# GpSimd's anchor scatter placed at the end of each step of four frames

## The chip, the cores and the metric

One Trainium2 chip, one core. The metric is the device time of one execution in microseconds. The kernel before took 4107.07 us (median of three runs, 4096.9 to 4112.48).

## The reference

The input x has 16 clips of 16 frames, each frame with one class token and 14 x 14 patches of 768 channels. What is computed, in float32:

```
ph     = patch @ down_w.T + down_b                  # 768 -> 192 channels
delta  = difference of ph to the frame before (0 for frame 0)
local  = LN(1x1(gelu(depthwise 3x3(ph))))
trans  = LN(mlp(1x1(gelu(depthwise 3 over time(delta)))))
idx    = the 8 patches of each frame with the largest mean |delta|
tok    = (ph + delta)[idx]; attention of each anchor rank over the 16 frames; two projections
amap   = LN(zeros with the anchor tokens added at idx)
gw     = softmax over three gates, from the clip's mean |delta| and mean anchor token
fused  = gw0 * local + gw1 * trans + gw2 * amap
out    = patch + fused @ up_w.T + up_b; class token + mean(fused) @ cls_w.T + cls_b
```

The third term is sparse: `amap` is a constant for each channel but at the 8 chosen patches of a frame. So the kernel adds the constant everywhere and then adds `Z` (what the normalised anchor differs from it) at the 8 patches of each frame. This last addition is the scatter.

## The kernel before, in words

The 256 frames are worked on in 64 steps of four frames (two pairs of two frames, 392 columns each). A step is numbered q = 4b + j, with b the clip and j = 0 to 3. Channels 0 to 127 of both pairs lie in slots 0 and 1 of a tile, channels 128 to 191 of the two pairs in the two partition halves of slot 2.

Each engine has its instruction order written out by hand, with semaphores between the engines, and works in a step on several stages of the pipeline at once. In step q:

- TensorE (`step` at L587) projects the frames of q down (`down_big` twice, `down_small`), sums the squares of q-2 over channels by products with ONES (`stats`, L409 to L413, which waits for GpSimd's `sq_summed`), projects the finished frames of k = q-5 up in three pairs of blocks (`up_pair`, L456), and does the 1x1 products, the salience and the MLP of q-1. `up_pair(k, 0)` waits at L465 for `scattered`, that is for the scatter of k = q-5. Next behind it are `up_pair(k, 1)` with the local 1x1 product (`local_whole`, L415, waits for ScalarE's gelu), `salience`, `up_pair(k, 2)`, `hidden` and the rest.
- ScalarE copies and biases out of PSUM, does the gelus and squares (`square_local` L811, `square_transition` L832), and starts the fused frames of q-4 (`weigh`, L852).
- VectorE (`step` at L1349) adds the local term to the fused frames of q-4 (`fuse`, which counts `fused`), does the 18 taps of the 3x3 convolution of q-1 (L1189, L1192) with the two Newton steps of q-2 between them (L1199, L1202), then `residual` 0 (L1228, waits for the second product of the up projection), the deltas, the temporal taps, `topk` and the other five residuals, with `frame_sums` last.
- GpSimd (`step` at L1043) adds the halves of |delta| (`sum_abs`, L983) and of the squares (`sum_squares`, L990; branch 0 is local, branch 1 is the transition), multiplies the transition by its reciprocal deviation (`norm_transition`, L997, L1001), gathers the 32 anchors of q (`gather`, L1024) and scatters the 32 anchors of q-4 (`scatter`, L1027 to L1041). Gather and scatter first load eight indices of a frame into registers (L1007) and then issue eight operations of 128 partitions x 2 elements, four times over. `scatter` waits for `fused`.

The step with j = 0 has an order of its own (`chain_step`), as the attention and the gates of the clip before are threaded through it. There, GpSimd's scatter of the clip's first four frames already stands at the end, behind `sum_squares(q - 1, 1)`. In the steps with j = 2 and 3 the scatter is the first thing of the step, and with j = 1 it stands between `sum_abs` and `sum_squares(q - 1, 0)`.

The fused frames lie in FU, which has two slots, by the parity of j. A slot is written again by `weigh` after `frame_sums` of two steps earlier. SyncE's queue issues every large transfer: the inputs of q+1, and the blocks of the residual with their stores. GpSimd issues none.

The steps run as a hardware loop over clips 1 to 14, with clip 0 ahead of it and clip 15 behind it. Steps with a scatter of this kind (`with_fuse`) are those of clips 1 to 15, so there are 15 of each j.

Of the kernel before, what the change touches and what calls it, by code (L numbers as in the profile page):

```python
# [84 lines left out]
def build(nc, xp, xcls, wdown, w96, wsetup, wcls, w2, aout, v96, v48, v128, consts, out, outcls):  # L85
    ds = bass.ds
    with ExitStack() as ctx:
# [3 lines left out]
        def sem(name):  # L91
            return ctx.enter_context(nc.semaphore(name))
# [104 lines left out]
        abs_summed = sem("abs_summed")  # L197
# [10 lines left out]
        sq_summed = sem("sq_summed")  # L208
# [15 lines left out]
        scattered = sem("scattered")  # L224
# [19 lines left out]
        def hold(eng, semaphore, value):  # L244

            eng.wait_ge(semaphore, value)
            eng.sem_inc(holds, 1)
# [28 lines left out]
        def back(b, j, n):  # L276

            return b + (j - n) // QB, (j - n) % QB

        def number(b, j):  # L280
            return b * QB + j
# [679 lines left out]
        def _(pool):  # L961
# [16 lines left out]
            def sum_abs(q):  # L978
                pool.wait_ge(gathered, q)
                pool.wait_ge(abs_ready, 2 * q + 2)  # L980
                for p in range(2):
                    at = AD[HALF[p], p, :]
                    last = tt(at, at, AD[HALF[p], 2, :], ALU.add)  # L983
                last.then_inc(abs_summed, 1)

            def sum_squares(n, branch):
                pool.wait_ge(sq_ready, 2 * n + (branch + 1))
                for p in range(2):
                    at = SQ[HALF[p], branch, p, :]
                    last = tt(at, at, SQ[HALF[p], branch, 2, :], ALU.add)  # L990
                last.then_inc(sq_summed, 1)

            def norm_transition(n, j):
                pool.wait_ge(newton_c, 2 * n + 4)
                pool.wait_ge(sq_summed, 2 * n + 2)
                at = NRM[:, 1, j, 0:2, :]
                tt(at, at, RY[:, 1, :, :], ALU.mult).then_inc(normed_big, 1)  # L997
                pool.wait_ge(normed_big, n + 1)
                for p in range(2):
                    at = NRM[HALF[p], 1, j, 2, :]  # L1000
                    last = tt(at, at, RY[HALF[p], 1, p, :], ALU.mult)  # L1001
                last.then_inc(normed_trans, 1)

            def tokens(b, j):

                for i in range(4):
                    yield i // 2, i % 2, nc.values_load_multi_w_load_instructions(  # L1007
                        IDX[QUAD * i:QUAD * i + 1, number(b, j) & (2 * QB - 1), :], engines=[pool.engine],
                        min_val=0, max_val=HW - 1)[1]

            def column(p, f, j, r):
                return p * HANC + (2 * j + f) * TOPK + r

            def gather(b, j):
                q = number(b, j)
                pool.wait_ge(topk_step, 3 * q + 3)
                pool.wait_ge(pd_ready, q + 1)
                if j == 0 and not (isinstance(b, int) and b == 0):
                    pool.wait_ge(chain_dve, after("dve", b - 1, "tok"))
                for p, f, frame in tokens(b, j):  # L1020
                    src = PD[:, 0::2, :] if p == 0 else PD[:, 1:3, :]
                    for r, token in enumerate(frame):
                        col = column(p, f, j, r)
                        last = nc.gpsimd.tensor_copy(G[:, :, col:col + 1], src[:, :, ds(token + f * HW, 1)])  # L1024
                last.then_inc(gathered, 1)

            def scatter(b, j):  # L1027
                k = number(b, j)
                for p, f, frame in tokens(b, j):
                    if p + f == 0:  # L1030
                        hold(pool, fused, k + 5)
                    if p == 1 and f == 0:

                        last.then_inc(scattered_a, 1)
                        pool.wait_ge(scattered_a, k + 1)
                    place = FU[:, j & 1, 0::2, :] if p == 0 else FU[:, j & 1, 1:3, :]
                    for r, token in enumerate(frame):
                        col = column(p, f, j, r)
                        at = place[:, :, ds(token + f * HW, 1)]
                        last = tt(at, at, Z[:, :, col:col + 1], ALU.add)  # L1040
                last.then_inc(scattered, 1)  # L1041

            def step(b, j, with_stats=True, with_fuse=True, with_local=True):  # L1043
                q = number(b, j)
                if with_fuse and j > 1:
                    pool.wait_ge(sq_summed, 2 * q - 2)
                    scatter(*back(b, j, 4))
                if with_stats:
                    norm_transition(q - 2, back(b, j, 2)[1])
                sum_abs(q)  # L1050
                if with_fuse and j == 1:
                    pool.wait_ge(abs_summed, q + 1)
                    scatter(*back(b, j, 4))
                    pool.wait_ge(scattered, q - 3)
                if with_local:
                    sum_squares(q - 1, 0)
                    pool.wait_ge(sq_summed, 2 * q - 1)
                else:
                    pool.wait_ge(abs_summed, q + 1)
                gather(b, j)  # L1060
                if with_local:
                    pool.wait_ge(gathered, q + 1)
                    sum_squares(q - 1, 1)

            def chain_step(b, with_a=True):
                q = number(b, 0)
                norm_transition(q - 2, 2)
                if with_a:
                    sum_abs(q)
                sum_squares(q - 1, 0)  # L1070
                if with_a:
                    pool.wait_ge(sq_summed, 2 * q - 1)
                    gather(b, 0)
                    pool.wait_ge(gathered, q + 1)
                sum_squares(q - 1, 1)
                pool.wait_ge(sq_summed, 2 * q)
                scatter(b - 1, 0)

            step(0, 0, False, False, False)
            step(0, 1, False, False)  # L1080
            step(0, 2, True, False)
            step(0, 3, True, False)
            chain_step(1)
# [438 lines left out]
```

## Time and profile before

| what | value |
|---|---|
| median of three runs | 4107.07 us |
| the profiled execution's own time | 4101.56 us |
| its span, first to last instruction | 4099.8 us |
| mean granted TensorE clock | 0.919 of full |
| TensorE matmul busy | 3335.9 us, 81% |
| VectorE busy | 2740.0 us, 67% |
| GpSimd busy | 1808.8 us, 44% |
| ScalarE busy | 1586.8 us, 39% |
| DMA queues' packets, share of 16 engines | 34.4% |

Busy shares are means over all stages. Within the loop the four steps of a clip repeat almost to the tenth of a microsecond, so one clip can be read for all; the clip whose steps begin at 2000.56 us is taken. Rows of a timeline give the start, the length, the engine, the source line, the operation, the operands, how many instructions are merged, and in brackets how long the engine was idle before it and who released it.

### The profile page before, as it was taken

How to read it: one execution, taken by the hardware profiler on the slowest of the kernel's cores; microseconds unless marked ns; L12 is line 12 of the kernel's file. 1: busy time of each engine (PE TensorE's matmuls, PEld its weight loads, DVE VectorE, ACT ScalarE, POOL GpSimd, SP SyncE). 2: the span in 40 equal slices, each digit the busy share in tenths (PEclk: the TensorE clock that was granted, in tenths of full speed). 3: DMA queues.
4: the chain of work that ended last, by engine and by line, in shares of the span. 5: the costliest groups of instructions: out<-in, count | busy, mean ns of one | idle time of the engine just before them, and what ended most of it. 6: DMA issues, size and time to landing. Idle time of an engine off the chain costs nothing.

```text
span 4099.8 us, 61262 instructions
## 1 busy us (share of the span) xinstructions
PE 3335.9 (81%) x13160; PEld 1649.5 (40%) x13160; DVE 2740.0 (67%) x3996; ACT 1586.8 (39%) x2291; POOL 1808.8 (44%) x4691
## 2 busy tenths in 40 slices
PE   6778888887878978888888888888789788888876
PEld 3333434444434434434444344443344344344333
DVE  4767677667676776677676776766767766776654
ACT  3434334334433434334343343343334343443430
POOL 3436254453434535254362544535345352543612
PEclk9989999999999989999899999999999899998988
DMA  4123243342333433234332433423334332343225
GB/s 130 67 76 122 84 142 111 111 142 90 124 110 103 142 111 126 91 131 134 118 118 89 142 107 115 142 81 133 110 103 142 111 119 98 130 135 114 91 87 188
DMA packets 233681, 473.64 MB, mean 116 GB/s; under 512 B 18752, under 2 KB 215680, under 8 KB 216640
## 3 DMA queue, kind: packets, MB, share of 16 engines
q1 hardware_dynamic: 233280, 469.23, 34.4%
q8 instruction: 137, 2.24, 0.2%
q14 instruction: 264, 2.16, 0.2%
HBM read 314.25 MB, written 154.93 MB: 114 GB/s over the span
## 4 chain that ended last, share of the span: by engine, by line
PE 32%; issue 22%; DVE 15%; POOLq 14%; POOL 11%; ACT 3%; DMA 1%; DVEq 1%; SPq 0%; ACTq 0%
POOLq L1007 12%; PE PS L480 5%; PE PS L445 4%; PE PS L491 4%; PE PS L398 3%; POOL G L1024 3%; POOL FU L1040 3%; DVE CVB L1192 3%; PE PS L482 3%; PE PS L421 2%; POOL SQ L990 2%; PE PS L412 2%; DVE TV L1176 2%; PE PS L406 2%; PE PS L449 2%
## 5 line engine op out<-in xcount | busy, mean ns | idle before, releaser
L1040 POOL TENSOR_TENSOR FU<-FU,Z 128x2 f32 x2048 | 686.4, 375 | 474.6 <-issue 438.8
L1024 POOL COPY G<-PD 128x2 f32 x2048 | 383.2, 245 | 775.3 <-issue 775.3
L445 PE MATMUL PS<-FU,W 128*128 128x392 f32 x1536 | 594.8, 522 | 84.5 <-DVE SQ L1199 28.3
L1192 DVE SCALAR_TENSOR_TENSOR CVB<-PHB,VA,CVB 128x826 f32<-128x826 f32 x512 | 609.6, 1191 | 1.9
L398 PE MATMUL PS<-XA,WD 128*128 128x392 f32 x1536 | 550.9, 508 | 25.0 <-issue 24.1
L1228 DVE SCALAR_TENSOR_TENSOR XC<-PS,VP,XC 128x784 f32<-128x784 f32 x384 | 389.6, 1028 | 197.1 <-PE PS L449 169.7
L990 POOL TENSOR_TENSOR SQ<-SQ 64x392 f32<-64x392 f32 x256 | 282.0, 1102 | 351.1 <-ACT SQ L811 285.2
L445 PEld LDWEIGHTS PS<-FU,W 128*128 128x128 f32 x1536 | 286.0, 199 | 353.3 <-issue 86.2
L480 PE MATMUL PS<-TV,W1P 128*128 128x392 f32 x768 | 326.0, 550 | 113.0 <-ACT TV L815 86.3
L421 PE MATMUL PS<-GL,W 128*128 128x392 f32 x256 | 159.4, 767 | 301.2 <-ACT GL L840 301.2
L398 PEld LDWEIGHTS PS<-XA,WD 128*128 128x128 f32 x1536 | 295.2, 196 | 269.1 <-issue 84.2
L821 ACT ACTIVATE H<-PS,VP 128x784 f32<-128x784 f32 x192 | 175.4, 914 | 529.1 <-PE PS L482 529.1
L1192 DVE SCALAR_TENSOR_TENSOR CVS<-PHS,VA,CVS 128x406 f32<-128x406 f32 x512 | 361.8, 707 | 1.8
L412 PE MATMUL PS<-SQ,ONES 128*128 128x392 f32 x512 | 210.3, 547 | 163.4 <-POOL SQ L990 159.8
L1216 DVE SCALAR_TENSOR_TENSOR FU<-NRM,GG,FU 128x784 f32<-128x784 f32 x64 | 74.7, 1167 | 378.8 <-ACT FU L856 378.8
L449 PE MATMUL PS<-FU,W 64*128 64x392 f32 x1536 | 313.8, 517 | 0.0
L983 POOL TENSOR_TENSOR AD<-AD 64x392 f32<-64x392 f32 x128 | 158.3, 1237 | 330.7 <-ACT AD L800 324.9
L491 PE MATMUL PS<-H,W 128*128 128x392 f32 x768 | 278.4, 505 | 0.0
L406 PE MATMUL PS<-XA,WD 128*64 128x392 f32 x1536 | 266.9, 496 | 0.0
L997 POOL TENSOR_TENSOR NRM<-NRM,RY 128x784 f32<-128x784 f32 x64 | 129.1, 2017 | 310.8 <-DVE RY L1202 280.8
L480 PEld LDWEIGHTS PS<-TV,W1P 128*128 128x128 f32 x768 | 138.0, 200 | 263.7 <-issue 157.4
L1199 DVE SCALAR_TENSOR_TENSOR SQ<-PS,EPSC,SQ 128x784 f32<-128x784 f32 x128 | 131.7, 1029 | 149.8 <-ACT SQ L850 148.0
(199 smaller groups left out, 4745.9 us busy)
## 6 DMA issues: line engine op xcount, KB each, us to landing
XA<-xp SPq DMA_DIRECT2D x128, 1176.0 KB, 6.7
XC<-xp SPq DMA_DIRECT2D x384, 392.0 KB, 3.5
out<-XC SPq DMA_DIRECT2D x384, 392.0 KB, 3.7
W<-w SPq DMA_DIRECT2D x1, 1056.0 KB, 6.1
W<-w SPq DMA_DIRECT2D x2, 528.0 KB, 8.7
XA<-xcls SPq DMA_DIRECT2D x1, 768.0 KB, 6.5
outcls<-XA SPq DMA_DIRECT2D x1, 768.0 KB, 3.3
WD<-wdown SPq DMA_DIRECT2D x1, 576.0 KB, 4.0
```

What stands on the lines that cost most here:

```text
L398: last = mm(PS[:, p, 0:PT], WD[:, k, 0:BIG], XA[:, p, k, :], start=(k == 0), stop=(k == KC - 1))
L406: last = mm(PS[HALF[p], 2, 0:PT], WD[:, k, BIG:A], XA[:, p, k, :], start=(k == 0), stop=(k == KC - 1))
L445: mm(PS[:, bank + p, 0:PT], UP[:, 0, 128 * m:128 * m + 128], FU[:, par(k), p, :], start=True, stop=False)
L449: last = mm(PS[:, bank + p, 0:PT], UP[HALF[p], 1, 128 * m:128 * m + 128], FU[HALF[p], par(k), 2, :], start=False, stop=True)
L480: mm(PS[:, bank + p, 0:PT], W1P[:, 0, 128 * m:128 * m + 128], TV[:, p, :], start=True, stop=False)
L491: last = mm(PS[:, p, 0:PT], W2[:, k, 0:BIG], H1[:, k, p, :], start=(k == 0), stop=(k == KH - 1))
L990: last = tt(at, at, SQ[HALF[p], branch, 2, :], ALU.add)
L1007: yield i // 2, i % 2, nc.values_load_multi_w_load_instructions(IDX[QUAD * i:QUAD * i + 1, number(b, j) & (2 * QB - 1), :], engines=[pool. ...
L1024: last = nc.gpsimd.tensor_copy(G[:, :, col:col + 1], src[:, :, ds(token + f * HW, 1)])
L1040: last = tt(at, at, Z[:, :, col:col + 1], ALU.add)
L1192: tap = stt(out=dst, in0=src, scalar=LDW[:, h, k:k + 1], in1=dst, op0=ALU.mult, op1=ALU.add)
L1228: stt(out=XC[:, slot, :, :], in0=banks(bank, 2), scalar=VP[:, KH + m:KH + m + 1], in1=XC[:, slot, :, :], op0=ALU.add, op1=ALU.add).then_in ...
```

## The change

In the steps with j = 1, 2 and 3, GpSimd's scatter of q-4 is issued last, behind `sum_squares(q - 1, 1)`, with one wait for GpSimd's own `sq_summed` between them. The two old places, with their waits for GpSimd's own semaphores, are gone. `chain_step`, the tail of the kernel and all other engines' orders stay.

```diff
             def step(b, j, with_stats=True, with_fuse=True, with_local=True):
                 q = number(b, j)
-                if with_fuse and j > 1:
-                    pool.wait_ge(sq_summed, 2 * q - 2)
-                    scatter(*back(b, j, 4))
                 if with_stats:
                     norm_transition(q - 2, back(b, j, 2)[1])
                 sum_abs(q)
-                if with_fuse and j == 1:
-                    pool.wait_ge(abs_summed, q + 1)
-                    scatter(*back(b, j, 4))
-                    pool.wait_ge(scattered, q - 3)
                 if with_local:
                     sum_squares(q - 1, 0)
                     pool.wait_ge(sq_summed, 2 * q - 1)
@@
                 if with_local:
                     pool.wait_ge(gathered, q + 1)
                     sum_squares(q - 1, 1)
+                if with_fuse:
+                    pool.wait_ge(sq_summed, 2 * q)
+                    scatter(*back(b, j, 4))
```

## Rows read from the trace of the kernel before

**Rows 1.** The page: busy time, share of the span and instructions, by engine.

```profile
PE 3335.9 (81%) x13160; PEld 1649.5 (40%) x13160; DVE 2740.0 (67%) x3996; ACT 1586.8 (39%) x2291; POOL 1808.8 (44%) x4691
```

**Rows 2.** Windows, the steps j = 1, 2, 3, 0; columns PE, PEld, DVE, ACT, POOL, clock, DMA.

```profile
2000.56:2055.14 54.58, 48.12 (x174) 23.30 (x174) 39.56 (x52) 20.11 (x30) 28.18 (x79) 0.94 0.52 171
2055.14:2115.80 60.66, 48.33 (x176) 23.04 (x174) 38.90 (x51) 23.33 (x33) 34.49 (x89) 0.92 0.37 120
2115.80:2167.91 52.11, 47.40 (x177) 22.88 (x175) 39.42 (x52) 23.03 (x33) 31.50 (x73) 0.97 0.42 140
2167.91:2249.29 81.38, 62.60 (x300) 33.02 (x299) 52.60 (x93) 32.54 (x47) 18.81 (x51) 0.90 0.19 65
```

**Rows 3.** Timeline of PE, steps j = 2, 3 and the chain step.

```profile
2070.60 2.98 PE L412 MATMUL PS<-SQ,ONES 128*128 128x392 f32 x4 [9.92 <-POOL SQ L990]
...
2130.64 2.90 PE L445 MATMUL PS<-FU,W 128*128 128x392 f32 x8
...
2139.15 2.39 PE L421 MATMUL PS<-GL,W 128*128 128x392 f32 x4 [4.10 <-ACT GL L840]
...
2188.24 1.58 PE L445 MATMUL PS<-FU,W 128*128 128x392 f32 x4 [1.74 <-DVE SQ L1199]
...
2200.00 2.98 PE L421 MATMUL PS<-GL,W 128*128 128x392 f32 x4 [9.32 <-ACT GL L840]
```

**Rows 4.** Waits over 13 clips of the loop, 503.78 to 3742.98 us: total, times, longest.

```profile
POOL NRM L997 <- DVE RY L1202: 221.9, 13, 17.1
...
PE PS L412 <- POOL SQ L990: 129.0, 13, 9.9
```

**Rows 5.** Timeline of POOL, steps j = 1, 2, 3 and the chain step.

```profile
2030.16 2.11 POOL L983 TENSOR_TENSOR AD<-AD 64x392 f32<-64x392 f32 x2 [7.48 <-ACT AD L800]
...
2048.89 2.08 POOL L990 TENSOR_TENSOR SQ<-SQ 64x392 f32<-64x392 f32 x2 [0.18 <-POOL FU L1040]
...
2067.95 2.59 POOL L990 TENSOR_TENSOR SQ<-SQ 64x392 f32<-64x392 f32 x2 [0.17 <-POOL G L1024]
...
2117.87 2.72 POOL L990 TENSOR_TENSOR SQ<-SQ 64x392 f32<-64x392 f32 x2 [0.69 <-ACT SQ L832]
...
2131.19 9.40 POOL L1040 TENSOR_TENSOR FU<-FU,Z 128x2 f32 x16 [0.80 <-POOL FU L1040]
...
2152.16 2.08 POOL L990 TENSOR_TENSOR SQ<-SQ 64x392 f32<-64x392 f32 x2 [4.39 <-ACT SQ L811]
...
2169.97 2.32 POOL L990 TENSOR_TENSOR SQ<-SQ 64x392 f32<-64x392 f32 x2 [0.76 <-ACT SQ L832]
2189.36 2.08 POOL L997 TENSOR_TENSOR NRM<-NRM,RY 128x784 f32<-128x784 f32 x1 [17.07 <-DVE RY L1202]
```

**Rows 6.** Timeline of ACT: the squares of local and transition, step j = 1 and after.

```profile
2038.15 1.17 ACT L811 ACTIVATE SQ<-NRM 128x1176 f32<-128x1176 f32 x1
...
2055.88 1.18 ACT L832 ACTIVATE SQ<-NRM 128x1176 f32<-128x1176 f32 x1
```

**Rows 7.** Timeline of DVE: indices of step j = 1, first residual of step j = 3.

```profile
2040.44 0.17 DVE L1244 COPY IDX<-IDN 128x8 uint32 x1 [0.23 <-DVE IDN L1242]
...
2138.08 1.03 DVE L1228 SCALAR_TENSOR_TENSOR XC<-PS,VP,XC 128x784 f32<-128x784 f32 x1
```

**Rows 8.** Timeline of POOL in two short windows, 2135 to 2137 and 2139 to 2141.

```profile
2134.54 3.13 POOL L1040 TENSOR_TENSOR FU<-FU,Z 128x2 f32 x4
...
2138.93 1.66 POOL L1040 TENSOR_TENSOR FU<-FU,Z 128x2 f32 x2
```

**Rows 9.** Windows: clip 15's step j = 1, and two stretches from `up_pair(k, 0)` on.

```profile
3742.98:3799.52 56.54, 48.63 (x177) 23.43 (x175) 38.34 (x54) 20.08 (x30) 30.68 (x71) 0.91 0.52 171
3765.31:3799.52 34.21, 33.73 (x119) 15.79 (x119) 17.24 (x27) 11.18 (x17) 15.64 (x39) 0.91 0.44 142
2082.29:2115.80 33.51, 31.10 (x120) 14.42 (x118) 21.54 (x29) 12.64 (x20) 16.57 (x48) 1.00 0.66 217
```

**Rows 10.** Timeline of PE, step j = 1 of clip 15.

```profile
3765.31 5.60 PE L445 MATMUL PS<-FU,W 128*128 128x392 f32 x8 [7.43 <-POOL FU L1040]
```

## The prediction, made before the changed kernel ran

> **What bounds the kernel now.** I read the page's busy line first: TensorE is busy for 81% of the span, no other engine for more than 67% [rows 1]. So TensorE's order sets the pace, and what counts is where it stands still. The windows by step say how long each step is from TensorE's first product to that of the next: 54.6, 60.7, 52.1 and 81.4 us for j = 1, 2, 3 and the chain step, 248.7 us in all [rows 2]. Steps 2 and 3 do the same products and differ by 8.6 us. The timeline of TensorE shows why: in step 2 it stands for 9.92 us at the `stats` of the transition, released by GpSimd's `sum_squares`; in step 3 it passes there and only stands for 4.10 us at L421, for the gelu behind VectorE's taps [rows 3]. The table of waits has the first of these once in each of 13 clips, 129.0 us together [rows 4]. Last, the timeline of GpSimd: it is late there because in step 1 the scatter stands between `sum_abs` (done at 2032.27) and `sum_squares` 0 (2048.89), and pushes the gather and `sum_squares` 1 (2067.95) behind itself. Before the chain step's `norm_transition` it waits for 17.07 us with nothing to do [rows 5].
>
> **What the change moves.** GpSimd's cyclic order is nearly the same as before: behind `sum_squares` 1 of steps 1 and 2 there already was a scatter, the next step's. It now is the scatter of one step earlier. New is that none stands in the middle of step 1, and that one stands behind step 3, where GpSimd was idle. Operations, register loads and DMAs are the same in number; GpSimd issues no DMA, and no queue is passed. The added wait is for a semaphore that GpSimd has itself just raised; the chain step has it in the same place, and no work but the scatter is queued behind it, so I cost it at nothing. What changes is the time at which `scattered` is counted. TensorE's `up_pair(k, 0)` of steps 2 and 3 and the first `up_one` of the chain step used a scatter done about a step earlier; now they use the one that GpSimd starts when TensorE is already in that step.
>
> **Step 1: nothing.** Its own first `up_pair` uses the chain step's scatter, which stays. GpSimd is free at 2032.27, so `sum_squares` 0 starts when ScalarE's square ends, 2039.3 [rows 6], and ends at 2041.4; the indices are there at 2040.6 [rows 7]. In step 3, which has no scatter in its middle, the gather took from 2154.24 to 2169.21, 15.0 us [rows 5]. So it would end at 2056.4, before ScalarE's square of the transition (2057.06) [rows 6], and `sum_squares` 1 would start with that, as in step 3. The 9.92 us at `stats` go.
>
> **Steps 2 and 3: a new stall at `up_pair(k, 0)`.** Both now have step 3's pattern, whose TensorE starts at 2115.80 [rows 2]. On this scale `sum_squares` 1 ends at 2120.59, that is +4.79, and the scatter behind it ends at 2140.59, +24.79, 20.0 us [rows 5]. TensorE wants `up_pair(k, 0)` at 2130.64, +14.84 [rows 3]. So it will stand there for nearly 10 us, twice a clip, where before it stood once.
>
> How long is the scatter in its new place? It runs at the same phase as the old one, beside the same taps of VectorE. In that stretch four of its operations take 3.13 us [rows 8], while the second half as a whole is 16 operations in 9.40 us [rows 5]. At 3.13 us for four, some nine are through when the taps end and VectorE's residual 0 begins, at 2138.1 [rows 7]. The last two start at 2138.93 and take 1.66 us [rows 8]. That leaves five in about 0.8 us, 0.15 us each, beside a VectorE operation that reads PSUM, and one slow one at the very end, beside the deltas. After the change VectorE has to wait for `up_pair(k, 0)` before residual 0, so it is idle from 2138.1 on, and the slow last operation should be a quick one: the end is 2139.3, +23.5. The lower bound is the taps' end with all of it through, +22.5, the upper one the old +24.8. I take +23.5.
>
> The Trainium skill, page "SBUF — State Buffer", section "Who interferes with whom", says that a VectorE instruction with two SBUF inputs contends with a GpSimd instruction that reads SBUF, and one with at most one SBUF input doesn't. By that rule the last operation is indeed freed, and the sum is the 40 us below; taking the old 20.0 us as it stands would give 80 us.
>
> What follows such a stall is in the trace once. In clip 15's step 1 the chain step's scatter came late, and TensorE stood for 7.43 us at just this place; the eight products then took 5.60 us [rows 10] where step 3 needs 2.90 [rows 3], and the granted clock of that step is 0.91 against 0.97 [rows 2, 9]. From there to the next step it is 34.21 us [rows 9], with the gelu's wait gone. Without the clock's loss, in step 2, it is 33.5 us [rows 9]. I take 34.2, since the stall here is longer still.
>
> A step is then 23.5 + 34.2 = 57.7 us. Step 2 falls by 3.0, step 3 rises by 5.6: +2.7 us for a clip before rounding.
>
> **The chain step: nothing.** The scatter starts at 2172.29 and, at 17 to 20 us, ends at 2189.3 to 2192.3 [rows 5]. TensorE's `up_one(0)` stands at 2188.24, so it is up to 4 us late, but behind it TensorE has 9.32 us idle until the gelu at 2200.00 [rows 3], which covers it. `norm_transition` goes from 2189.36 to 2192.3 at the latest; its readers are in the next step. If that cover failed, because GpSimd's work then runs beside more of the taps ahead of the gelu, it would cost those 2.9 us a clip; a gain there is excluded, as nothing is taken away.
>
> **The sum.** 15 clips x 2.7 us = +40 us. Against the profiled execution's own 4101.6 us this is 4142; the median of the runs is 5.5 us above that execution, so 4147 for it.
>
> **The rivals.** A measurement of this kernel can tell about 0.5%, 20.5 us, from no change.
>
> *A, the scatter stays 20.0 us long* (the end is not freed, or it starts later): a step is 24.8 + 34.2 = 59.0, the clip +5.3, the run +80 us, 4187. For it speaks the only row at this phase; against it that the row's last operation ran beside work that will not be there. 0.13.
>
> *B, the chain step pays too*: 2.9 x 15 = 44 us on top of the forecast, 4191. Against it stand 9.32 us of cover. 0.08.
>
> *C, the trade is even*: the scatter ends at +22.5 and the rest takes 33.5 to 34.2, so a step is 56.0 to 56.7 and the clip -0.8 to +0.6 us: 4095 to 4116. It needs both small terms to be smaller than I take them. 0.13.
>
> *D, faster*: the mechanism is the scatter's length beside the taps. The break-even is a step of 56.4 us, so an end at +22.2, a scatter of 17.4 us. The one in step 1 took 16.6 us, from 2032.27 to 2048.89, mostly beside other VectorE work [rows 5]; at that length the end is +21.4, the step 55.6, the clip -1.6: 4083. The pace of the taps, which end only at 2138.1, speaks against it. 0.05.
>
> **How the numbers follow.** The forecast has 0.61. With A and B that makes 0.82 for slower by over 0.5%; C is within it, 0.13; D is faster, 0.05. The range leaves out D, the lower part of C and what lies beyond A and B: 4112 to 4190.
>
> **What would show it.** In the changed profile, L412's wait for GpSimd should be gone from the loop, and a wait of 8 to 9 us of L445 for the scatter should stand in each step 2 and 3, some 250 us in all; both steps should be 57.7 us long, step 1 and the chain step as now. VectorE's residual 0 should wait 7 to 8 us for TensorE in both. In the chain step the 17.07 us of idle GpSimd should be a scatter. It would be wrong if the scatter ended before VectorE's taps (towards D), if it ended over a microsecond behind them (A), or if the chain step's gelu came later than now (B).

## The result, and the profile after

The changed kernel takes 4117.19 us (median of 20 runs, 4111.84 to 4124.45) against 4106.9 us before (20 runs). The ratio is 1.0029, 95% interval 1.0022 to 1.0036: slower by 10.3 us, within half a percent. Forecast was +40 us. The profiled execution is one of the slower of the 20: 4122.41 us, span 4120.6, 20.8 us more than the profiled one of before.

The table of waits over the same stretch as [rows 4], 13 clips of the loop (line numbers behind the edit are 4 lower for VectorE):

```profile
DVE XC L1224 <- PE PS L449: 294.1, 90, 8.1
...
PE PS L445 <- POOL FU L1040: 226.3, 26, 8.7
PE PS L421 <- ACT GL L840: 198.2, 26, 9.3
```

The wait of L412 for `sum_squares`, 129.0 us before [rows 4], is no longer in the loop. In its place TensorE waits at L445 for the scatter, 26 times in 13 clips, 226.3 / 26 = 8.70 us each. VectorE's residual 0 waits with it, up to 8.1 us. The wait for the gelu at L421 stood 39 times in this stretch before (in steps 1, 3 and the chain step); 26 are left, as step 3 has none any more. GpSimd's 17 us of idle time ahead of the chain step's `norm_transition` [rows 5] is gone too. So the trade happened as forecast; what it was worth did not. The timelines of GpSimd and TensorE, step 2 of clip 2 (clips count from 0), which begins at 567.20 us; TensorE's also has the same place in steps 3 and, one clip on, 2:

```profile
575.20 6.60 POOL L1040 TENSOR_TENSOR FU<-FU,Z 128x2 f32 x16 [3.20 <-issue]
582.69 7.98 POOL L1040 TENSOR_TENSOR FU<-FU,Z 128x2 f32 x16 [0.89 <-POOL FU L1040]
590.63 1.83 POOL L997 TENSOR_TENSOR NRM<-NRM,RY 128x784 f32<-128x784 f32 x1
```

```profile
590.80 4.32 PE L445 MATMUL PS<-FU,W 128*128 128x392 f32 x8 [8.70 <-POOL FU L1040]
...
647.31 5.07 PE L445 MATMUL PS<-FU,W 128*128 128x392 f32 x8 [8.70 <-POOL FU L1040]
...
840.84 5.58 PE L445 MATMUL PS<-FU,W 128*128 128x392 f32 x8 [8.71 <-POOL FU L1040]
```

The scatter ends at 590.67, +23.5 on the step's scale, where the forecast put it; before, its second half took 9.40 us [rows 5], now 7.98. TensorE stands for 8.70 us each time. But the eight products behind this one and the same stall take 4.32, 5.07 or 5.58 us. They would take 2.90 at full clock [rows 3]. The windows of steps 2, 3, chain and 1, then of steps 2 and 3 of the next clip (columns as in [rows 2]):

```profile
567.20:623.71 56.51, 47.20 (x176) 22.84 (x175) 36.27 (x51) 23.12 (x33) 29.34 (x73) 0.94 0.39 129
623.71:680.90 57.19, 47.87 (x176) 23.22 (x175) 36.46 (x52) 23.04 (x33) 29.50 (x73) 0.91 0.38 127
680.90:763.43 82.53, 64.90 (x300) 33.73 (x299) 52.91 (x94) 32.56 (x47) 28.32 (x83) 0.88 0.19 64
763.43:817.23 53.80, 47.13 (x174) 22.86 (x174) 39.77 (x52) 20.10 (x30) 23.48 (x63) 0.94 0.53 174
817.23:875.01 57.78, 48.47 (x177) 23.21 (x175) 36.28 (x51) 23.12 (x33) 29.34 (x73) 0.91 0.38 126
875.01:932.79 57.78, 48.46 (x177) 23.28 (x175) 36.44 (x52) 23.04 (x33) 29.50 (x73) 0.91 0.38 126
```

Some clips have the forecast's step of 57.7 us twice; the others have 56.5 and 57.2. Of the 13 clips of this stretch (2 to 14) 8 are of the second kind, 4 of the first, and one is at 58.1 and 58.0; clip 1, ahead of them, is of the first kind too. A clip of the first kind costs 57.78 x 2 - 112.77 = +2.8 us [rows 2], one of the second +0.9 us. What differs is the granted clock, in windows of the stall's end and of the products behind it, first of the step at 567.20, then of the one at 817.23 (the column behind POOL's):

```profile
586.00:590.80 4.80, 0.00 (x0) 0.00 (x1) 3.56 (x5) 1.28 (x2) 4.80 (x13) 0.59 0.72 306
590.80:592.80 2.00, 2.00 (x3) 1.17 (x4) 0.00 (x0) 0.00 (x0) 1.92 (x2) 0.50 0.00 0
592.80:595.10 2.30, 2.30 (x8) 1.03 (x6) 0.00 (x0) 0.00 (x0) 1.76 (x2) 0.80 0.00 0
...
836.00:840.84 4.84, 0.00 (x0) 0.01 (x1) 3.60 (x5) 1.28 (x2) 4.84 (x14) 0.51 0.74 313
840.84:843.60 2.76, 2.76 (x4) 1.50 (x5) 0.00 (x0) 0.00 (x0) 2.67 (x2) 0.50 0.00 0
843.60:846.40 2.80, 2.80 (x7) 1.06 (x5) 0.00 (x0) 0.00 (x0) 1.01 (x1) 0.52 0.00 0
```

In both, the clock falls to its lower level (0.50, that is 1.2 GHz) while TensorE stands idle. In the first it is back at 2.4 GHz within the eight products; in the second it stays low to their end.

### The profile page after: what moved, and what is told of

It reads as the page before. It is cut to its first block, busy times and chain, and to the rows that moved or that the text cites. A ratio compares the mean times of both kernels' runs of the same rounds, so it can differ in the third digit from the quotient of the medians.

```text
span 4120.6 us, 61205 instructions
## 1 busy us (share of the span) xinstructions
PE 3338.8 (81%) x13160; PEld 1652.9 (40%) x13160; DVE 2655.3 (64%) x3996; ACT 1584.3 (38%) x2291; POOL 1778.5 (43%) x4691
## 3 DMA queue, kind: packets, MB, share of 16 engines
q1 hardware_dynamic: 233280, 469.23, 34.2%
## 4 chain that ended last, share of the span: by engine, by line
PE 40%; issue 18%; DVE 15%; POOL 9%; POOLq 8%; ACT 5%; DMA 2%; DVEq 1%; SPq 0%; ACTq 0%
PE PS L445 8%; POOLq L1007 7%; PE PS L480 7%; PE PS L491 6%; POOL FU L1040 5%; PE PS L482 4%; PE PS L421 3%; PE PS L498 3%; POOL SQ L990 3%; PE PS L449 3%; DVE CVB L1188 2%; DVE XC L1224 2%; DVE TV L1172 2%; DVE SQ L1195 1%; DMA out<-XC 1%
## 5 line engine op out<-in xcount | busy, mean ns | idle before, releaser
L445 PE MATMUL PS<-FU,W 128*128 128x392 f32 x1536 | 653.9, 566 | 348.2 <-POOL FU L1040 293.4
L1040 POOL TENSOR_TENSOR FU<-FU,Z 128x2 f32 x2048 | 778.3, 420 | 362.5 <-issue 315.5
L1024 POOL COPY G<-PD 128x2 f32 x2048 | 292.2, 201 | 850.4 <-issue 850.3
L445 PEld LDWEIGHTS PS<-FU,W 128*128 128x128 f32 x1536 | 308.6, 214 | 638.9 <-issue 357.7
L398 PE MATMUL PS<-XA,WD 128*128 128x392 f32 x1536 | 539.2, 499 | 20.9 <-issue 20.0
L983 POOL TENSOR_TENSOR AD<-AD 64x392 f32<-64x392 f32 x128 | 134.8, 1053 | 561.2 <-ACT AD L800 557.4
L421 PE MATMUL PS<-GL,W 128*128 128x392 f32 x256 | 145.1, 705 | 235.5 <-ACT GL L840 235.5
L837 ACT ACTIVATE GL<-CVB 128x784 f32<-128x784 f32 x64 | 55.1, 861 | 397.7 <-DVE CVB L1188 397.7
L449 PEld LDWEIGHTS PS<-FU,W 64*128 64x128 f32 x1536 | 134.3, 189 | 171.3 <-issue 119.5
L412 PE MATMUL PS<-SQ,ONES 128*128 128x392 f32 x512 | 186.7, 502 | 13.4 <-POOL SQ L990 9.7
```

Of the source, the lines that this page charges most:

```text
L398: last = mm(PS[:, p, 0:PT], WD[:, k, 0:BIG], XA[:, p, k, :], start=(k == 0), stop=(k == KC - 1))
L421: mm(PS[:, p, 0:PT], LPW[:, 0, 0:BIG], GL[:, p, :], start=True, stop=False)
L445: mm(PS[:, bank + p, 0:PT], UP[:, 0, 128 * m:128 * m + 128], FU[:, par(k), p, :], start=True, stop=False)
L449: last = mm(PS[:, bank + p, 0:PT], UP[HALF[p], 1, 128 * m:128 * m + 128], FU[HALF[p], par(k), 2, :], start=False, stop=True)
```

## The experiments

Ratios are to the kernel before. The main theory was that the stall at `up_pair(k, 0)` and the clock behind it make the result; what each run tests, and its rival, stand in its expectation.

**Keep TensorE busy in the new stall.** The changed kernel with products that nobody reads, into the salience's PSUM bank while it is idle. Each counts as two in the trace, so ten are x20 there:

```diff
+            def filler(q, n=10):
+                pe.wait_ge(topk_step, 3 * q - 1)
+                for _ in range(n):
+                    mm(PS[:, 3, 0:PT], WD[:, 0, 0:BIG],
+                       WD[:, 0:3, :].rearrange("p k n -> p (k n)")[:, 0:PT], start=True, stop=True)
@@ step
+                    if j > 1:
+                        filler(q)
                     up_pair(k, 0)
```

> The changed kernel, with ten extra products into the salience's idle PSUM bank ahead of up_pair(k, 0) in steps 2 and 3, so that TensorE is busy for about 7 of the 8.7 us in which it stood there. Nothing that the output depends on is touched. Theory 1 (the size of the change's loss hangs on the TensorE clock granted after the new stall, and the profile of the changed kernel has the eight products behind it at 4.3, 5.1 or 5.6 us): the wait for the scatter still ends at +23.5 us of the step, the eight products take 2.9 us, both steps are some 55.1 to 55.5 us in every clip instead of 56.5 to 57.8, which is 3.7 to 4 us a clip less than the changed kernel, about 4060 us, ratio to the kernel before 0.989. Theory 2 (the spread has another cause, such as the port that GpSimd and VectorE contend for): 4110 to 4120 us, spread as in the changed kernel.

Measured: 4051.15 us, ratio 0.9871 (0.9855 to 0.9888), 66 us less than the changed kernel. TensorE's timeline of step 2, which begins at 557.82:

```profile
572.65 6.85 PE L412 MATMUL PS<-WD 128*128 128x392 f32 x20
...
581.41 2.90 PE L450 MATMUL PS<-FU,W 128*128 128x392 f32 x8 [1.91 <-POOL FU L1047]
```

```profile
581.41:612.89 31.48, 30.88 (x118) 14.49 (x119) 16.86 (x27) 9.99 (x15) 10.82 (x31) 1.00 0.48 154
```

The scatter is waited for until +23.59, as without the products, and the eight products then take 2.90 us, at a clock of 1.00. Steps 2 and 3 are 55.1 and 55.0 us in every clip: from +23.59 on 31.5 us are left, 2.7 less than the 34.21 of [rows 9]. The spread is gone with the low clock. Theory 1 holds: steps 2 and 3 together are 4.4 us a clip shorter than in the changed kernel, 15 times that is the 66 us, and the clock behind the stall is what differs.

**Shorten the scatter.** The changed kernel without the last of the four frames in the moved scatters (8 of their 32 anchors are not added):

```diff
                 for p, f, frame in tokens(b, j):
+                    if 2 * p + f >= frames:
+                        continue
@@ end of step
-                    scatter(*back(b, j, 4))
+                    scatter(*back(b, j, 4), 3)
```

> The changed kernel, with the last of the four frames left out of the moved scatters of steps 1, 2 and 3 (8 of their 32 anchors are not added). Theory 1 (each microsecond by which the scatter ends later than +14.8 us goes into the step one for one): the scatter ends at +21 to +21.6 us instead of +23.5, each of steps 2 and 3 falls by 2 to 2.5 us against the changed kernel to 54 to 55.5, in all 4040 to 4065 us, ratio 0.984 to 0.990. Rival (TensorE would have to wait for VectorE's taps and the gelu, +23.3 us, anyway): steps 2 and 3 as in the changed kernel, 4110 to 4120 us.

Measured: 4070.24 us, ratio 0.9910 (0.9894 to 0.9927).

```profile
583.95 5.50 PE L445 MATMUL PS<-FU,W 128*128 128x392 f32 x8 [7.09 <-POOL FU L1042]
```

```profile
577.44 6.38 POOL L1042 TENSOR_TENSOR FU<-FU,Z 128x2 f32 x8 [0.89 <-POOL FU L1042]
```

The wait is 7.09 instead of 8.70 us, because the third frame alone, beside the taps, takes 6.38 us. 1.61 us less twice in 15 clips is 48 us, and the run is 47 us below the changed kernel: nothing absorbs the end of the scatter. That the two agree so closely is in part luck. The clips now alternate, with steps 2 and 3 of 56.1 and 55.3 us, then 55.3 and 54.9; in the mean that is 3.8 us a clip below the changed kernel, 0.5 more than the waits, and the chain step with step 1 gives 0.6 back. The range was missed because the wait shrank by 1.6 us and not by 2 to 2.5.

**Move only step 3's scatter.**

```diff
-                if with_fuse and j > 1:
+                if with_fuse and j == 2:
                     pool.wait_ge(sq_summed, 2 * q - 2)
                     scatter(*back(b, j, 4))
@@ end of step
+                if with_fuse and j == 3:
+                    pool.wait_ge(sq_summed, 2 * q)
+                    scatter(*back(b, j, 4))
```

> The kernel before, with only step 3's scatter moved to the end of its step. Theory 1 (the chain step's idle GpSimd and its 9.3 us of idle TensorE cover the scatter in full, and step 3 uses the scatter of step 2, which is early here): steps 0, 1 and 2 as before, step 3 at 52.1 us, 4100 to 4112 us, ratio 0.998 to 1.002. Rival B of the prediction (the chain step pays): the chain step is up to 2.9 us longer, up to 4150 us, ratio up to 1.011.

Measured: 4154.47 us, ratio 1.0120 (1.0104 to 1.0137). Both expectations missed the place. The windows of steps 2, 3 and the chain step:

```profile
562.53:623.21 60.68, 48.35 (x176) 23.05 (x175) 38.88 (x51) 23.32 (x33) 34.72 (x89) 0.92 0.37 120
623.21:678.87 55.66, 47.86 (x177) 23.22 (x175) 39.44 (x52) 23.03 (x33) 16.40 (x42) 0.94 0.38 131
678.87:760.20 81.33, 62.49 (x300) 32.95 (x299) 52.66 (x93) 32.54 (x47) 28.39 (x83) 0.90 0.19 65
```

The chain step, with its scatter, is as long as before (81.38 in [rows 2]), so it pays nothing. But step 3, from which work was only taken, grew from 52.11 to 55.66 us. GpSimd's `norm_transition` now runs right behind VectorE's second Newton step, beside the last taps. The four taps beside it take 1.07, 2.22, 1.82 and 1.38 us; alone such taps take 1.06 and 0.63 in turn. So TensorE waits longer for the gelu:

```profile
639.48 2.61 POOL L997 TENSOR_TENSOR NRM<-NRM,RY 128x784 f32<-128x784 f32 x1 [11.48 <-DVE RY L1205]
```

```profile
640.30 2.22 DVE L1195 SCALAR_TENSOR_TENSOR CVS<-PHS,VA,CVS 128x406 f32<-128x406 f32 x1
```

```profile
649.65 2.98 PE L421 MATMUL PS<-GL,W 128*128 128x392 f32 x4 [7.19 <-ACT GL L840]
```

**The same with `norm_transition` of step 3 behind `sum_abs`.**

```diff
-                if with_stats:
+                if with_stats and not (with_fuse and j == 3):
                     norm_transition(q - 2, back(b, j, 2)[1])
                 sum_abs(q)
+                if with_fuse and j == 3:
+                    pool.wait_ge(abs_summed, q + 1)
+                    norm_transition(q - 2, back(b, j, 2)[1])
```

> The kernel with only step 3's scatter moved, and with step 3's norm_transition behind sum_abs instead of ahead of it. Theory 1 (in the run with only the scatter moved, step 3 grew by 3.6 us because norm_transition then ran beside VectorE's last taps and held them up, where before the scatter had kept it back until they were done): step 3 is 52.1 us again, the wait for the gelu at L421 is 4.1 us again instead of 7.2, 4100 to 4112 us. Rival (the longer step 3 comes from something else, the chain step's scatter or the order of the queues): step 3 stays at 55.7 us, 4150 us.

Measured: 4125.91 us, ratio 1.0038 (1.0025 to 1.0052); step 3 is 53.4 us.

```profile
653.52 2.33 PE L421 MATMUL PS<-GL,W 128*128 128x392 f32 x4 [4.10 <-ACT GL L840]
...
666.42 1.58 PE L445 MATMUL PS<-FU,W 128*128 128x392 f32 x4 [1.17 <-DVE XC L1234]
```

The wait for the gelu is 4.10 us again, as in [rows 3], and 28.6 of the 47 us are back. The rest stands at a new wait of 1.17 us for VectorE, beside whose next work `norm_transition` now runs. So in the kernel before, the scatter at the start of steps 2 and 3 had a use that no row showed by itself: it kept `norm_transition` off the taps. The changed kernel keeps that, as each of these steps still begins behind a scatter.

**Keep the clock in the old stall.** The kernel before, with 12 and then 14 such products in step 2 ahead of the stats of the transition:

```diff
+                    if with_ups and j == 2:
+                        filler(q, 12)
                     stats(q - 2, 1, 6)
```

> The kernel before, with twelve extra products into the salience's idle PSUM bank ahead of the stats of the transition in step 2, so that TensorE is busy for some 8.2 of the 9.92 us in which it stands there. Theory 1 (each stall of TensorE costs, beside its own length, up to 2.7 us of a lower clock in the products behind it, in the kernel before as in the changed one): the four products of the stats go from 2.98 to 1.5 us and the twelve behind them from 4.9 to 4.1, step 2 falls from 60.7 to 58.4, 4107 - 15 x 2.3 = 4072 us, ratio 0.991 to 0.993. Theory 2 (the loss is special to the new place, at up_pair): no change, 4107 us.

Measured: 4102.64 us, ratio 0.9995 (0.9986 to 1.0004). Step 2 is 60.2 to 60.4 us. The clock was not kept, so this did not test it:

```profile
575.13:577.16 2.03, 0.01 (x1) 0.00 (x0) 0.05 (x1) 0.00 (x0) 1.92 (x2) 1.00 0.00 0
577.16:579.08 1.92, 1.92 (x5) 1.02 (x6) 0.00 (x0) 0.00 (x0) 0.00 (x0) 0.74 0.00 0
```

> As the run with twelve extra products in the kernel before's stall at stats in step 2, with fourteen (about 9.6 of the 9.9 us, so under a microsecond of idle TensorE is left instead of 2.0). There the granted clock still fell behind the extra products, to 0.74 and 0.77 in the products after the stall, and the step only lost 0.3 us. Theory 1 (what a stall costs beside its length is the clock alone, and in that run it was not kept): now it stays at full, the four products take 1.5 and the twelve 4.1 us, step 2 is 58.2 to 58.6 us, 4070 to 4075 us, ratio 0.991 to 0.993. Rival (in the kernel before VectorE's newton and taps behind the stats set the pace, so faster products give nothing): step 2 stays at 60.3, 4100 us.

Measured: 4146.37 us, ratio 1.0101 (1.0084 to 1.0118). Now the clock is 1.00 from the stats to the salience (581.00 to 603.50), and the step is longer, 63.1 us:

```profile
581.72 1.58 PE L417 MATMUL PS<-SQ,ONES 128*128 128x392 f32 x4 [0.71 <-POOL SQ L997]
583.14 4.11 PE L398 MATMUL PS<-XA,WD 128*128 128x392 f32 x12
...
607.39 1.58 PE L444 MATMUL PS<-AD,PICK 128*64 128x196 f32 x8 [3.89 <-POOL AD L990]
```

```profile
588.51 5.09 POOL L1047 TENSOR_TENSOR FU<-FU,Z 128x2 f32 x8 [2.48 <-issue]
...
599.12 2.03 POOL L1004 TENSOR_TENSOR NRM<-NRM,RY 128x784 f32<-128x784 f32 x1
...
604.23 3.11 POOL L990 TENSOR_TENSOR AD<-AD 64x392 f32<-64x392 f32 x2
```

The products that come sooner wait again at the salience, for `sum_abs` behind the scatter and `norm_transition`. The salience begins 41.1 us after the step's first product, as in the kernel before (41.2, where it waited 1.82 us). So up to there step 2's pace is set by GpSimd's row of work from the late `sum_squares` on, not by the clock. Behind it the clock counts again: the wait is now 3.89 us, and it is followed by the lower level.

```profile
607.39:614.00 6.61, 6.61 (x18) 3.38 (x18) 2.77 (x7) 1.35 (x2) 2.04 (x3) 0.55 0.62 186
```

```profile
608.90 5.09 PE L450 MATMUL PS<-FU,W 128*128 128x392 f32 x8
```

The salience's products take 1.58 us and these eight 5.09; in the kernel before they take 0.88 and 3.19, at a clock of 1.00. That is 2.6 us, and the step is 2.5 us longer. The clock was kept in one stall and lost in the next, which neither expectation had.

**Better orders for step 1's scatter.** First, the kernel before with step 1's scatter in halves around `sum_abs`:

```diff
+                if with_fuse and j == 1:
+                    pool.wait_ge(normed_trans, q)
+                    scatter_half(*back(b, j, 4), 0)
+                    pool.wait_ge(scattered_a, q - 3)
                 sum_abs(q)
                 if with_fuse and j == 1:
                     pool.wait_ge(abs_summed, q + 1)
-                    scatter(*back(b, j, 4))
+                    scatter_half(*back(b, j, 4), 1)
```

> The kernel before, with step 1's scatter cut in two halves of two frames each, one ahead of sum_abs and one behind it; the scatters of steps 2 and 3 stay at the start. Theory 1 (the 9.92 us stall at stats in step 2 comes from the 16.4 us of scatter between sum_abs and sum_squares 0 alone, and GpSimd has 7.5 us free ahead of sum_abs and 7 us behind it): sum_squares 1 of step 1 no longer comes late, step 2 becomes 52 to 53.5 us, 7 to 8.6 us a clip less, 3980 to 4000 us, ratio 0.970 to 0.974. Rival (the first half pushes sum_abs and with it the salience and topk, so that the time is lost there): step 1 grows by 2 to 5 us, and the gain is half or less, 4030 to 4080 us.

Measured: 4060.43 us, ratio 0.9888 (0.9871 to 0.9904). Step 1 is 54.1 to 55.0 us long, as before, step 2 is 56.8, the stall at the stats 6.12 us:

```profile
568.90 5.21 POOL L1024 COPY G<-PD 128x2 f32 x8 [2.44 <-issue]
574.28 2.95 POOL L990 TENSOR_TENSOR SQ<-SQ 64x392 f32<-64x392 f32 x2 [0.17 <-POOL G L1024]
```

The gather starts three microseconds after where it would have to, and that puts its last eight copies beside step 2's first taps, where they take 5.21 instead of 1.03 us. The time is in the rival's range, but not in its way: step 1 did not grow.

Second, the whole scatter at the start of step 1, and `norm_transition` behind `sum_abs`:

```diff
-                if with_fuse and j > 1:
+                if with_fuse:
                     pool.wait_ge(sq_summed, 2 * q - 2)
+                    if j == 1:
+                        pool.wait_ge(scattered, q - 4)
                     scatter(*back(b, j, 4))
-                if with_stats:
+                if with_stats and not (with_fuse and j == 1):
                     norm_transition(q - 2, back(b, j, 2)[1])
+                if with_fuse and j == 1:
+                    pool.wait_ge(scattered, q - 3)
                 sum_abs(q)
                 if with_fuse and j == 1:
                     pool.wait_ge(abs_summed, q + 1)
-                    scatter(*back(b, j, 4))
-                    pool.wait_ge(scattered, q - 3)
+                    norm_transition(q - 2, back(b, j, 2)[1])
```

> The kernel before, with the scatter at the start of step 1 as well (directly behind the chain step's) and step 1's norm_transition behind sum_abs; steps 2 and 3 unchanged, so no scatter comes late for up_pair. Theory 1: the two scatters end about when |delta| is there (+34 us), norm_transition fills GpSimd's idle time ahead of the squares and no longer holds up the taps, so step 1 loses some 3 us of its wait for the gelu and step 2 most of its 9.9 us at stats: step 1 at 52 to 53, step 2 at 52.5 to 54.5, 9 us a clip less, 3960 to 3990 us, ratio 0.965 to 0.972. Rival (the second scatter runs at the pace of the taps and makes sum_abs, the salience and the gather late): step 1 stays at 54.5, step 2 at 57, 4040 to 4070 us.

Measured: 4008.52 us, ratio 0.9768 (0.9753 to 0.9783).

```profile
500.71:557.80 57.09, 49.11 (x174) 23.66 (x174) 38.79 (x53) 20.13 (x30) 33.94 (x101) 0.94 0.49 164
557.80:609.98 52.18, 47.48 (x177) 22.89 (x175) 39.25 (x51) 23.11 (x33) 31.31 (x69) 0.97 0.41 139
```

Step 2 has neither stall, 52.18 us against 60.66 before. Step 1 gained from the free taps (the gelu's wait is 3.17 us, 5.84 before) but lost more at the salience, which waited 4.21 us for `sum_abs`, and behind it (eight products of 4.59 us, 3.10 before). So the time lies between the two ranges: step 2 as theory 1 had it, step 1 not.

Third, from that order, three frames of the scatter ahead of `sum_abs` and the fourth behind it (`scatter_part` does the frames it is given):

```diff
                     if j == 1:
                         pool.wait_ge(scattered, q - 4)
-                    scatter(*back(b, j, 4))
+                        scatter_part(*back(b, j, 4), (0, 1, 2))
+                        pool.wait_ge(scattered_b, b)
+                    else:
+                        scatter(*back(b, j, 4))
@@
-                if with_fuse and j == 1:
-                    pool.wait_ge(scattered, q - 3)
                 sum_abs(q)
                 if with_fuse and j == 1:
                     pool.wait_ge(abs_summed, q + 1)
+                    scatter_part(*back(b, j, 4), (3,))
                     norm_transition(q - 2, back(b, j, 2)[1])
```

> The kernel with step 1's scatter at the start and norm_transition behind sum_abs, with three frames of that scatter ahead of sum_abs and the fourth behind it. Theory 1 (step 1 grew to 56.5 us because the whole scatter made sum_abs 4.2 us late for the salience, and nothing else): the wait at L439 falls under 1 us, step 1 is 52.5 to 54 us, steps 2 and 3 stay at 52.2 and 52.1, 3960 to 3975 us, ratio 0.964 to 0.968. Rival (the frame behind makes the squares late for step 2): step 1 shorter, but step 2 longer by as much, 4000 to 4010 us.

Measured: 4093.36 us, ratio 0.9971 (0.9959 to 0.9984). The salience no longer waits, and step 1 is 51.8 us. But the rival's mechanism came, at more than its price: from the fourth frame's 2.71 us of register loads on, all is later, the last copies of the gather again fall beside the taps (5.37 us), and the stats wait 7.67 us. Step 2 is 61.8 us, 9.6 more than in the order before it, and the run misses both ranges.

Last, fillers ahead of the local products (4 in a step, 11 in the chain step) and of the chain step's first hidden product (5), on the third order and on the second:

```diff
+                    filler(q, 4)
                     up_pair(k, 1, (lambda: local_whole(n), lambda: local_rows(n)))
```

> The kernel with three frames of step 1's scatter ahead of sum_abs and one behind it, with the extra products ahead of the local products and of the chain step's first hidden product. From the run without the split, where these gave 53 us: theory 1: the same 50 us on top, 3905 to 3930 us, ratio 0.951 to 0.957. Rival (with no wait left in step 1 the extra products there are themselves in the way): 3940 to 3960 us.

> The kernel of the run before (scatter at the start of step 1, its norm_transition behind sum_abs), with extra products into the idle salience bank ahead of the local product in every step (4 there, 11 in the chain step) and 5 ahead of the chain step's first hidden product. Theory 1 (keeping TensorE busy in its waits for the gelus keeps the clock up): 1 to 2 us less behind each of five waits a clip, 6 to 9 us a clip, so 90 to 130 us less than the run before, 3850 to 3890 us, ratio 0.938 to 0.948. Rival (the waits for VectorE absorb what the faster products give, as VectorE is the next bound in these stretches): under 40 us less than the run before.

Measured: 4002.28 us, ratio 0.9749 (0.9733 to 0.9765), and 3955.52 us, ratio 0.9629 (0.9615 to 0.9644), the fastest version run. On the second order the products gave 53 us, about half of what theory 1 expected and more than its rival's 40; on the third 91 us, more than expected, but on a version some 120 us slower than I had put it, so the run lies above both its ranges. The windows of steps 1, 2, 3 and the chain step of the fastest version:

```profile
501.83:557.80 55.97, 50.00 (x182) 24.38 (x182) 36.46 (x52) 20.09 (x30) 33.45 (x100) 0.94 0.50 167
557.80:609.48 51.68, 48.83 (x184) 23.52 (x183) 39.17 (x51) 23.10 (x33) 31.38 (x69) 1.00 0.42 141
609.48:661.13 51.65, 48.83 (x184) 23.52 (x182) 39.35 (x52) 23.10 (x33) 31.54 (x73) 1.00 0.42 141
661.13:740.61 79.48, 72.86 (x333) 38.37 (x331) 53.02 (x94) 32.54 (x47) 18.85 (x51) 0.96 0.20 66
```

Steps 2 and 3 are at full clock and only half a microsecond shorter than [rows 2] have step 3: there TensorE still waits for the gelu behind VectorE's taps, 1.26 us behind the extra products.

## Why the prediction was wrong

- **What bounds the kernel: right.** The stall at the stats left with the scatter in the middle of step 1, as argued, and the runs with this scatter placed elsewhere moved it in the same way (52.18 us for step 2 without either stall).
- **The new stall: right in place, number and length.** 8.70 us against 23.5 - 14.8 = 8.7, in steps 2 and 3 of each clip. The shortened scatter shows that it counts nearly one for one.
- **The scatter's length: right.** 18.7 us, with its end freed of VectorE's last work. The second half took 7.98 instead of 9.40 us once VectorE was idle at its end. The Trainium skill's sentence (page "SBUF — State Buffer", section "Who interferes with whom") agrees with the trace in that.
- **"From there to the next step it is 34.21 us. I take 34.2": this is the step that failed.** It was read from a single stall, clip 15's, whose eight products took 5.60 us. "In the trace once" was a misreading: the trace before has three more waits of L445 for the scatter, 4.66, 8.50 and 3.40 us long, in clip 1 and at the end of the kernel. The eight products behind them took 5.17, 5.53 and 5.59 us, so at the most they would have lowered the term by 0.4 us. Behind the new stalls they took 4.3, 5.1 or 5.6, by where the clock's fall and return lay. So the rest of the step is 34.2 us in the slow kind of clip and 32.9 and 33.6 in the fast (from 590.80 to 623.71 and from 647.31 to 680.90). The run that kept the clock shows the term without any loss: 31.5 us. The bound of 33.5 that I drew from step 2 before, as the case without loss, was not that: it held another wait, of the salience for `sum_abs`, that the changed kernel does not have. The row of before:

```profile
2096.32 0.88 PE L439 MATMUL PS<-AD,PICK 128*64 128x196 f32 x8 [1.82 <-POOL AD L983]
```

- **The chain step: right in that it pays nothing, but not by the cover.** I had put the scatter there at 17 to 20 us and TensorE up to 4 us late. In the chain step that begins at 680.90 it took 15.8 us (685.07 to 700.88) and was done before TensorE asked; `up_one(0)` waits for VectorE, as before:

```profile
701.58 1.58 PE L445 MATMUL PS<-FU,W 128*128 128x392 f32 x4 [1.75 <-DVE SQ L1195]
```

- **The sum.** +40 us was 15 clips of +2.7. Over twelve clips, step 2 of one to step 2 of another, the loop takes 3007.11 us after and 2990.06 before, +1.42 us a clip:

```profile
567.20:3574.31 3007.11, 2480.17 (x9843) 1229.54 (x9841) 1983.95 (x2976) 1185.85 (x1716) 1325.44 (x3504) 0.92 0.35 116
```

  Steps 2 and 3 make 57.07 + 57.45 - 112.77 = +1.75 us of it, not 2.7; the chain step with step 1 is some 0.3 us shorter. Fifteen times 1.42 would be 21 us, and the profiled executions differ by 20.8, but that agreement is chance. TensorE begins step 1 of clip 1 6.7 us later after the change (253.69 against 246.96), when no scatter that the change moves has run yet. Four of them arise in one stretch of the same work, at a lower clock (before, then after):

```profile
178.38:246.96 68.58, 48.40 (x253) 27.01 (x251) 41.44 (x70) 28.29 (x41) 14.94 (x39) 0.88 0.09 36
181.20:253.69 72.49, 51.96 (x253) 29.37 (x251) 41.45 (x70) 28.29 (x41) 15.31 (x41) 0.81 0.09 34
```

  The run with fourteen extra products in the old order has a late start too (clip 1's step 2 at 314.60, as against 315.45 and 308.58), so this is no price of the change. From clip 1's step 1 to step 2 of clip 2 it is +0.4 us, over the 13 clips to step 2 of clip 15 +17.2, and from there to the end -3.4. Without the late start the profiled pair shows +14. Of the 26 us that the forecast is above that, the rest behind the stall makes 13 (13 clips at 1.7 instead of 2.7 us), the chain step with step 1 makes 5 (why it is shorter was not followed up), and 8 us come from counting clip 1 and clip 15 like the others: there step 2 was longer before (62.21 and 61.15 us) and the change gains more.
- **The median.** It moved by less, +10.3 us: the profiled execution of before lies 5.3 us below its median, that of after 5.2 above. The mean granted clocks of the 20 executions (0.911 to 0.916) fall as their times rise (correlation -0.67). More clips of the 56.5 kind would fit that, and so would a quicker start; which of them it was is not shown. What decides in a given execution which kind a clip is stays open.
- The chances had 0.13 for within half a percent (rival C), which asked for a shorter scatter and a shorter rest. The rest was shorter, the scatter not. With the loss taken as 1.4 to 2.7 us the range of the forecast would have begun near zero.

## To carry to other kernels

Moving work on an idle engine moves the time at which its result is there: look up who reads it, and at what point of its own order. Here one stall of 9.9 us became two of 8.7, and what these swallowed kept the sum near zero: the gelu's wait of 4.10 us in step 3, the salience's of 1.82 in step 2, and the low clock behind the old stalls. Where a forecast is a small difference of stalls, the price of the products behind each stall belongs into it as a range; here it reached lower (1.4 us) than any like stall of the trace before showed (2.3). A loop's gain per clip need not hold for its first and last clip. And taking work away from an engine can cost time, if it had kept other work off a busy stretch: step 3 grew by 3.6 us when its scatter left.

## What was not expected of the hardware

- The same stall of 8.70 us is followed by 1.4 to 2.7 us of lost clock, clip by clip in one execution.
- With extra products ahead, a rest of 1.91 us of idle TensorE left the clock at full in one kernel; 2.02 us in another did not (0.74 behind it), with 0.71 us it stayed at 1.00, until a wait of 3.89 us later in the step brought it to 0.55.
- Eight copies or additions of 128 x 2 elements on GpSimd take 1.03 to 1.25 us beside an idle VectorE and 5.1 to 6.4 beside the taps, so a delay of three microseconds that pushes them there more than doubles itself (5.21 for 1.03 us in the run with the halves).
